# First attention of a convolution and attention kernel: one 64-column projection for queries and keys

## The chip, the cores and the metric

The kernel runs on one core of a Trainium2 chip. The metric is the device time of one execution in microseconds (us); lower is better. The core has a matrix engine (TensorE, PE in the profile; its weight loads are PEld), a vector engine (VectorE, DVE), a scalar engine (ScalarE, ACT), GpSimd (POOL) and SyncE (SP), which issues the DMAs. Each engine works off its own instructions in order, and they wait for each other by semaphores. TensorE writes to PSUM, which has 8 banks of 512 numbers on each of 128 partitions.

## The reference

Four images of 64 x 64 positions with 128 channels go through two layers. Layer 0 is a gated convolution block with one attention; layer 1 is an attention of four heads and a mixture of experts, each behind a normalisation. The change lies in layer 0:

```python
c1 = conv_same(elu(x), W1, b1)
c2 = conv_same(c1, W2, b2)
a, b = split(c2, 2)
c3 = a * sigmoid(b)
f = c3.reshape(B, N, C)                     # N = 4096, C = 128
q = f @ Wq + bq                             # 4 columns
k = f @ Wk + bk                             # 4 columns
v = f @ Wv + bv                             # 16 columns
dot = einsum('bnd,bmd->bnm', q, k) / 4
dot = dot - (1 - mask) * 1e10               # mask: strictly below the diagonal
e = exp(dot - max(dot)) * mask
atten = (e / (sum(e) + 1e-10)) @ v
x = x + c3 + tile(atten, 8) @ W3 + b3
```

## The kernel before

The four images are worked off one after the other, by a loop on each engine that the semaphore `s_batch` keeps in step. An image's 4096 positions are 8 chunks of 512 (`J = 8`), or 32 tiles of 128. Line numbers are those of the profile.

**Layer 0 in a chunk.** TensorE runs the first convolution for all chunks (line 1126), then the second chunk by chunk (`conv2`, line 1158: 9 taps for the gate half, 9 for the other). ScalarE takes the tanh (line 594), VectorE makes `c3` (`gated`, line 759). `project0(j)` then multiplies the chunk by the weights: queries (line 1142) into one PSUM bank, keys (line 1143) into another, and values (line 1145, four products of 128 positions by 16 columns) into bank 7. The queries and keys are kept as high and low parts so that one product with rounded operands (fp32r) is accurate: the weights of 4 columns are repeated four times to 16 columns, ScalarE makes a high-part copy of some of the 16 rows, the others masked to zero (`high0`, line 585, once for queries and once for keys), and VectorE subtracts that copy from the biased product (`split0`, line 766, queries to `q0`, keys to `k0`), then adds the bias to the values (line 770).

**The attention.** Ahead of a chunk's softmax its row maxima are taken: `max_tile` multiplies 128 queries by 512 keys into bank 0 or 1 (line 1184), and VectorE reduces it (lines 792 and 797). `shift_row` (line 1195) turns the maxima into a row in bank 7, partition 32, and `keep_shift` (line 810) copies it into `q0`, partition 32. `scores0` (line 1206) then makes the shifted scores in banks 2 and 3 (from the 34th pair on also in 4 and 5), ScalarE exponentiates (line 618), GpSimd masks the diagonal (line 505), and `values0` (line 1219) accumulates the products with the values in bank 6. `finish0` (line 1230) applies W3; `divide0` (lines 815 to 819) and `residual0` (lines 828 to 835) add the result to the residual, the latter from bank 7, where `to_tokens0` (line 1240) has transposed `c3`.

**The order.** It is written out by hand. TensorE's loop over chunk `j` and its key chunks `d` mixes scores, values and, by `fill`, the taps of the convolution of chunk `j + 3` and the maximum tiles of chunk `j + 2`; `fill0` distributes them over the loop when the program is built. At the end of chunk `j` come `project0(j + 3)`, `values0(j, j)` and `to_tokens0(j - 1)`. Projections 0 and 1 lie between convolutions 0, 1 and 2 ahead of that loop, projection 2 between the first two scores, and projection 3 at the end of chunk 0.

**Banks and their waits.** A chunk's second convolution uses banks 4 and 5 (2 and 3 for chunk 1). Queries and keys go to banks 0 and 1 for chunks 0 and 1 and to 5 and 4 for the others, where the convolution of the same chunk has just been read out:

```python
def query_key_banks(j):
    return (0, 1) if j < 2 else (5, 4)
```

Bank 7 is shared by the values, the shift row and the transposes. So `project0` waits for the shift's copy (`s_mput`, line 1138) and for the residual's read (`s_t0s`, line 1140), `shift_row` waits for the values to be stored (`s_v0`, line 1189), and so does `to_tokens0` (line 1236). The first tap of a convolution waits for the split of the chunk before it (`s_qk0s`, line 1157), as the bank is the same.

**Start.** SP issues 39 loads of weights and constants (line 414) as soon as GpSimd has cleared two of the targets (`s_zero`, lines 465 and 466, waited for in line 412), and then the first image's loads. GpSimd goes on to clear borders and operands (`prepare`, lines 471 to 483).

Of the kernel before, what the change touches and what calls it, by code (L numbers as in the profile page):

```python
# [12 lines left out]
P = 128  # L13
# [21 lines left out]
def constants():  # L35

    import numpy as np
    c = np.zeros((P, C_COLS), np.float32)
    p = np.arange(P)
    c[:, C_ID:C_ID + P] = np.eye(P)  # L40

    tri = np.where(p[None, :] < p[:, None], 0.0, -4.0e10)
    c[:, C_TRI + CH - P:C_TRI + CH] = tri
    c[:, C_TRI0:C_TRI0 + P] = tri

    c[0, C_TRI0] = 0.0

    c[DV::32, C_DEN] = 1.0

    c[0:16, C_MASK] = [(r // DQK) % 2 for r in range(16)]  # L50
    c[0:16, C_MASK + 1] = [r // (2 * DQK) for r in range(16)]
    c[p, C_HEAD + p // D] = 1.0
    c[:, C_DESC:C_DESC + E] = np.arange(E, 0, -1)
    return c
# [113 lines left out]
def query_key_banks(j):  # L168
    return (0, 1) if j < 2 else (5, 4)
# [6 lines left out]
def conv_hybrid_kernel(nc, a, consts, out):  # L176
    with ExitStack() as ctx:
# [13 lines left out]
        wq0 = sb("wq0", [P, 16])  # L191
        wk0 = sb("wk0", [P, 16])
        wv0 = sb("wv0", [P, DV])
        bqk0 = sb("bqk0", [16, 2])
        bqk0m = sb("bqk0m", [16, 2])
# [179 lines left out]
        for g in range(4):  # L375
            weight_loads += [
                (wq0[:, DQK * g:DQK * g + DQK], a["L0_conv_Wq"]),
                (wk0[:, DQK * g:DQK * g + DQK], a["L0_conv_Wk"]),
                (bqk0[DQK * g:DQK * g + DQK, 0:1], a["L0_conv_bq"].rearrange("(c o) -> c o", o=1)),
                (bqk0[DQK * g:DQK * g + DQK, 1:2], a["L0_conv_bk"].rearrange("(c o) -> c o", o=1)),  # L380
                (w3all[32 * g:32 * g + DV, :, :], a["L0_conv_W3"].rearrange("(h d) c -> d h c", d=DV)),
                (eb[32 * g:32 * g + E, g, :], a["L1_ffn_expert_b"]),
            ]
# [26 lines left out]
        def _(sp):  # L410

            sp.wait_ge(s_zero, 2)
# [51 lines left out]
        def _(pool):  # L464
            pool.memset(w3all[:, :, :], 0.0).then_inc(s_zero, 1)
            pool.memset(eb[:, :, :], 0.0).then_inc(s_zero, 1)

# [88 lines left out]
        def _(act):  # L556
            act.wait_ge(s_prep, PREP)
            act.sem_inc(s_batch, 1)
            with act.Fori(0, B) as b:
# [19 lines left out]
                def high0(j):  # L579

                    act.wait_ge(s_qk0, b * J + j + 1)
                    if j:
                        act.wait_ge(s_qk0s, b * J + j)
                    for s, bank in enumerate(query_key_banks(j)):
                        last = act.activation(work[0:16, 2 + s, :].bitcast(F32R), ps[0:16, bank, :], ACT.Identity,
                                              bias=bqk0m[:, s:s + 1], scale=con[0:16, C_MASK + s:C_MASK + s + 1])
                    last.then_inc(s_hm0, 1)
# [128 lines left out]
        def _(dve):  # L716
# [14 lines left out]
            dve.tensor_tensor(bqk0m[:, :], bqk0[:, :], con[0:16, C_MASK:C_MASK + 2], ALU.mult).then_inc(s_prep, 1)  # L731
# [3 lines left out]
            with dve.Fori(0, B) as b:  # L735
# [27 lines left out]
                def split0(j):  # L763
                    dve.wait_ge(s_hm0, b * J + j + 1)
                    for s, (dst, bank) in enumerate(zip((q0, k0), query_key_banks(j))):
                        last = dve.scalar_tensor_tensor(dst[0:16, j, :], ps[0:16, bank, :], bqk0[:, s:s + 1],  # L766
                                                        work[0:16, 2 + s, :], ALU.add, ALU.subtract)
                    last.then_inc(s_qk0s, 1)
                    dve.wait_ge(s_v0m, b * J + j + 1)
                    dve.tensor_tensor(v0[:, CT * j:CT * j + CT, 0:DV],  # L770
                                      ps[:, 7, 0:CT * DV].rearrange("p (t d) -> p t d", d=DV),
                                      bv0[:, :].unsqueeze(1).broadcast_to([P, CT, DV]), ALU.add).then_inc(s_v0, 1)
# [324 lines left out]
        def _(pe):  # L1097
# [5 lines left out]
            with pe.Fori(0, B) as b:  # L1103
# [28 lines left out]
                def project0(j):  # L1132
# [4 lines left out]
                    if j >= 2:  # L1137
                        pe.wait_ge(s_mput, b * J + j - (j > 2))
                    if j >= 5:
                        pe.wait_ge(s_t0s, b * J + j - 4)  # L1140
                    q, k = query_key_banks(j)
                    mm(ps[0:16, q, :], wq0[:, :], c3[:, j, :], start=True, stop=True)  # L1142
                    mm(ps[0:16, k, :], wk0[:, :], c3[:, j, :], start=True, stop=True).then_inc(s_qk0, 1)
                    for i in range(CT):
                        last = mm(ps[:, 7, DV * i:DV * i + DV], c3[:, j, P * i:P * i + P], wv0[:, :],
                                  start=True, stop=True)
                    last.then_inc(s_v0m, 1)

                def conv2(j, first, end):
                    for n in range(first, end):  # L1150
                        half, k = 1 - n // TAPS2, n % TAPS2
                        if n == 0:
# [3 lines left out]
                            if j > 2:  # L1156
                                pe.wait_ge(s_qk0s, b * J + j)
                        last = mm(ps[:, conv_bank(j) + half, :], w2[:, k, P * half:P * half + P],  # L1158
# [16 lines left out]
                def max_tile(j, m):  # L1175
# [3 lines left out]
                    if m == 0:  # L1179
                        pe.wait_ge(s_qk0s, b * J + max(j + 1, 2))  # L1180
                    if k >= 2:
# [5 lines left out]
                def shift_row(j):  # L1187
                    pe.wait_ge(s_mneg, b * J + j + 1)
                    pe.wait_ge(s_v0, b * J + (2 if j < 2 else min(j + 2, J)))
# [8 lines left out]
                def scores0(j, i):  # L1198
# [3 lines left out]
                    if n == ONE_BUFFER0 + 1:  # L1202
                        pe.wait_ge(s_qk0s, b * J + J)
                    for k in range(2):
# [29 lines left out]
                def to_tokens0(j):  # L1234
                    pe.wait_ge(s_mput, b * J + min(j + 3, J))
                    pe.wait_ge(s_v0, b * J + min(j + 2 + AHEAD, J))
# [277 lines left out]
```

## Time and profile before

| | |
|---|---|
| median of 3 runs | 4768.68 us |
| lowest and highest | 4767.32 and 4778.63 us |
| the profiled execution | 4776.55 us |
| span of its profile | 4774.8 us |
| mean granted TensorE clock, share of full | 0.952 |
| TensorE busy | 4322.5 us, 91% |
| VectorE busy | 3291.2 us, 69% |
| ScalarE busy | 2701.1 us, 57% |
| GpSimd busy | 599.0 us, 13% |

The span runs from the first to the last instruction that the profile shows. Busy times add up the instructions of an engine; a matmul's end is modelled, and matmuls of a stream overlap at their ends, so the distance from one start to the next says more than a duration. A product of two fp32 operands has two records for each matmul. In a timeline a row with "x8" holds eight instructions in a row, and the bracket gives the engine's idle time before them and what ended it. The granted clock is the share of TensorE's full 2.4 GHz that it was given; its two levels are 2.4 and 1.2 GHz, so 0.75 for a stretch means half of it at each.

### The profile page before, as it was taken

What the parts mean: (1) busy time and instruction counts of PE and PEld (TensorE: products, weight loads), DVE (VectorE), ACT (ScalarE), POOL (GpSimd) and SP (SyncE); (2) the same over time, 40 slices, a digit from 0 to 9 for tenths busy, and PEclk for the clock granted to TensorE, in tenths of its full rate; (3) what the DMA queues carried; (4) which work ended last, traced back from release to release, by engine and by line L of the source; (5) the groups of instructions that cost most, each with busy time, mean ns of one, the idle gap of its engine ahead of it and who ended that gap; (6) DMA issues with size and microseconds to landing.
All of it is one profiled execution on the core that took longest, in us unless ns stands there. A gap on an engine that the chain in (4) does not pass through costs nothing.

```text
span 4774.8 us, 64582 instructions
## 1 busy us (share of the span) xinstructions
PE 4322.5 (91%) x20768; PEld 1922.2 (40%) x20768; DVE 3291.2 (69%) x3874; ACT 2701.1 (57%) x3296; POOL 599.0 (13%) x367
## 2 busy tenths in 40 slices
PE   6997999997899799999789979999978997999997
PEld 3443433334344333333434433333343443333334
DVE  1355889996236589999613658999861465899986
ACT  1124788883113488888311338888831134888873
POOL 1002011012100200100310020011030002001103
PEclk9999999997999999999799999999979998999997
DMA  1002000001000200000100020000010002000000
GB/s 48 0 1 45 22 14 14 8 8 44 7 1 1 57 16 9 14 8 8 46 5 1 1 60 14 8 14 8 7 49 3 1 1 60 14 8 14 13 3 18
DMA packets 75799, 80.60 MB, mean 17 GB/s; under 512 B 12688, under 2 KB 56880, under 8 KB 75440
## 3 DMA queue, kind: packets, MB, share of 16 engines
q1 hardware_dynamic: 75440, 76.07, 6.7%
q8 instruction: 194, 3.18, 0.3%
q14 instruction: 165, 1.35, 0.1%
HBM read 17.30 MB, written 8.39 MB: 5 GB/s over the span
## 4 chain that ended last, share of the span: by engine, by line
PE 85%; DVE 7%; issue 3%; SPq 3%; ACT 1%; POOL 0%; DMA 0%; DVEq 0%; ACTq 0%; POOLq 0%
PE ps L1352 24%; PE ps L1362 21%; PE ps L1158 11%; PE ps L1126 6%; PE ps L1484 5%; PE ps L1372 3%; PE ps L1219 3%; PE ps L1184 3%; PE ps L1206 2%; SPq L440 2%; DVE mx L792 1%; DVE work L871 1%; PE ps L1461 1%; PE ps L1302 1%; PE ps L1142 1%
## 5 line engine op out<-in xcount | busy, mean ns | idle before, releaser
L680 ACT ACTIVATE prob<-ps 128x1024 f32<-128x1024 f32 x2048 | 1986.1, 1024 | 405.7 <-PE ps L1352 405.7
L982 DVE TENSOR_TENSOR psums<-psums,prob 128x2048 f32<-128x2048 f32 x704 | 1633.0, 2320 | 44.8 <-ACT prob L680 28.0
L1352 PE MATMUL ps<-qst,kst 97*128 97x512 f32 x4096 | 1234.8, 424 | 22.8 <-DMA qst<-hi 22.8
L1362 PE MATMUL ps<-prob,v 128*32 128x512 f32 x8192 | 1086.0, 604 | 11.7 <-issue 7.7
L1352 PEld LDWEIGHTS ps<-qst,kst 97*128 97x128 f32 x4096 | 696.2, 189 | 964.4 <-ACT prob L680 802.7
L618 ACT ACTIVATE prob<-ps 128x1024 f32<-128x1024 f32 x288 | 289.0, 1024 | 506.1 <-PE ps L1206 505.3
L1158 PE MATMUL ps<-c,w 128*128 128x512 f32 x1152 | 560.5, 606 | 5.0 <-DVE k L766 5.0
L978 DVE TENSOR_TENSOR psums<-prob 128x2048 f32<-128x2048 f32 x160 | 404.0, 2525 | 206.0 <-ACT prob L680 206.0
L792 DVE TENSOR_REDUCE mx<-ps 128x1 f32<-128x512 f32 x448 | 302.5, 690 | 164.7 <-PE ps L1184 162.6
L1184 PE MATMUL ps<-k,q 128*128 128x512 f32 (+2 forms) x576 | 344.0, 613 | 31.7 <-DVE mx L792 20.1
L1362 PEld LDWEIGHTS ps<-prob,v 128*32 128x32 f32 x8192 | 165.2, 108 | 409.1 <-issue 370.9
L1158 PEld LDWEIGHTS ps<-c,w 128*128 128x128 f32 x1152 | 216.6, 193 | 205.6 <-issue 191.1
L1126 PE MATMUL ps<-c,w 128*128 128x512 f32 x576 | 264.7, 617 | 33.8 <-DVE c L751 33.8
L527 POOL TENSOR_TENSOR work<-work 128x512 f32<-128x512 f32 x28 | 89.7, 3204 | 1610.7 <-DVE work L934 1610.7
L505 POOL TENSOR_SCALAR_AFFINE_SELECT prob<-prob 128x128 f32<-128x128 f32 (+3 forms) x128 | 55.1, 455 | 1483.2 <-ACT prob L618 1483.2
L1484 PE MATMUL ps<-ew,xhT 128*128 128x512 f32 x512 | 228.3, 599 | 0.0
L708 ACT ACTIVATE prob<-ps,psums 128x128 f32<-128x128 f32 x512 | 146.4, 369 | 114.7 <-PE ps L1484 114.7
L1206 PE MATMUL ps<-q,k 128*128 128x512 f32 x576 | 193.6, 427 | 11.1 <-ACT prob L618 11.1
L1302 PE MATMUL ps<-con,work 128*128 128x128 f32 x256 | 60.8, 385 | 141.8 <-DVE work L871 141.8
L1184 PEld LDWEIGHTS ps<-k,q 128*128 128x128 f32 x576 | 107.1, 189 | 189.9 <-DVE mx L792 100.8
L1126 PEld LDWEIGHTS ps<-c,w 128*128 128x128 f32 x576 | 111.1, 196 | 173.9 <-issue 141.6
L574 ACT ACTIVATE c<-ps,b 128x512 f32<-128x512 f32 x32 | 22.1, 689 | 260.8 <-PE ps L1126 260.8
(154 smaller groups left out, 3260.2 us busy)
## 6 DMA issues: line engine op xcount, KB each, us to landing
kst<-prob SPq DMA_DIRECT2D x192, 128.0 KB, 2.4
qst<-hi SPq DMA_DIRECT2D x256, 64.0 KB, 2.0
prob<-in_x SPq DMA_DIRECT2D x16, 512.0 KB, 6.1
qst<-lo SPq DMA_DIRECT2D x128, 64.0 KB, 2.0
out<-work SPq DMA_DIRECT2D x32, 256.0 KB, 2.3
w<-in_L_conv_W SPq DMA_DIRECT2D x4, 1152.0 KB, 9.1
w<-in_L_conv_W SPq DMA_DIRECT2D x4, 576.0 KB, 7.6
ew<-in_L_ffn_expert_w SPq DMA_DIRECT2D x1, 512.0 KB
```

The costliest lines, as they stand in the source:

```text
L618: act.activation(prob[:, n % RING, 0:2, :], ps[:, bank:bank + 2, :], ACT.Exp, scale=0.25).then_inc(s_e0, 1)
L680: act.activation(prob[:, kt % RING, 2 * h2:2 * h2 + 2, :], ps[:, bank:bank + 2, :], ACT.Exp, scale=float(P) ** -0.5).then_inc(s_e1, 1)
L792: ins = dve.tensor_reduce(mx[:, qt, c:c + 1], ps[:, m % 2, :], AX_X, ALU.max)
L978: dve.tensor_tensor(group, prob[:, (kt - 1) % RING, :, :], prob[:, kt % RING, :, :], ALU.add).then_inc(s_sum, 1)
L982: dve.tensor_tensor(group, group, prob[:, kt % RING, :, :], ALU.add).then_inc(s_sum, 1)
L1126: last = mm(ps[:, 2 + j % 2, :], w1[:, k, :], inner(c0, j, k // 3, k % 3), start=(k == 0), stop=(k == 8))
L1158: last = mm(ps[:, conv_bank(j) + half, :], w2[:, k, P * half:P * half + P], inner(c1, j, k // 3, k % 3), start=(k == 0), stop=(k == TAPS2 ...
L1184: mm(ps[:, k % 2, 0:w], q0[:, j, P * qt:P * qt + P], k0[:, c, 0:w], start=True, stop=True).then_inc(s_ms, 1)
L1206: last = mm(ps[:, pair_bank0(n) + k, :], k0[:, kt // CT, P * (kt % CT):P * (kt % CT) + P], q0[:, j, :], start=True, stop=True)
L1352: last = mm(ps[:, bank + i, :], kst[0:97, h, P * kt:P * kt + P], qst[0:97, c % 2, h, :], start=True, stop=True)
L1362: last = mm(ps[D * h:D * h + D, 6, :], v1[:, kt, D * h:D * h + D], prob[:, kt % RING, h, :], start=(kt == 0), stop=(kt == T - 1))
L1484: last = mm(ps[:, 2 * (t % 3) + half, :], xhT[:, P * t:P * t + P], ew[:, 4 * half:4 * half + 4, :], start=True, stop=True)
```

## The change

Queries and keys get one weight tile of 64 columns: queries in columns 0 to 15, keys in 32 to 47, zeros elsewhere. One matmul writes both into one bank (0 for chunks 0 and 1, else 5), queries on partitions 0 to 15 and keys on 32 to 47. One ScalarE activation makes the high parts of all 64 partitions, with the mask in one column. VectorE's split reads the keys from partition 32 and still writes them to partition 0 of `k0`. The values go to the other bank of the pair (1, else 4) and no longer to bank 7. The waits follow the banks. The weight tile and its bias are cleared by GpSimd before the loads, which stay the same in number.

```diff
-    c[0:16, C_MASK + 1] = [r // (2 * DQK) for r in range(16)]
+    c[32:48, C_MASK] = [r // (2 * DQK) for r in range(16)]
...
-def query_key_banks(j):
-    return (0, 1) if j < 2 else (5, 4)
+def query_key_bank(j):
+    return 0 if j < 2 else 5
+
+
+def value_bank(j):
+    return 1 if j < 2 else 4
...
-        wq0 = sb("wq0", [P, 16])
-        wk0 = sb("wk0", [P, 16])
+        wqk0 = sb("wqk0", [P, 64])
...
-            sp.wait_ge(s_zero, 2)
+            sp.wait_ge(s_zero, 4)
...
+            pool.memset(wqk0[:, :], 0.0).then_inc(s_zero, 1)
+            pool.memset(bqk0[:, :], 0.0).then_inc(s_zero, 1)
...
-                    for s, bank in enumerate(query_key_banks(j)):
-                        last = act.activation(work[0:16, 2 + s, :].bitcast(F32R), ps[0:16, bank, :], ACT.Identity,
-                                              bias=bqk0m[:, s:s + 1], scale=con[0:16, C_MASK + s:C_MASK + s + 1])
-                    last.then_inc(s_hm0, 1)
+                    act.activation(work[0:64, 2, :].bitcast(F32R), ps[0:64, query_key_bank(j), :], ACT.Identity,
+                                   bias=bqk0m[:, 0:1], scale=con[0:64, C_MASK:C_MASK + 1]).then_inc(s_hm0, 1)
...
-                    for s, (dst, bank) in enumerate(zip((q0, k0), query_key_banks(j))):
-                        last = dve.scalar_tensor_tensor(dst[0:16, j, :], ps[0:16, bank, :], bqk0[:, s:s + 1],
-                                                        work[0:16, 2 + s, :], ALU.add, ALU.subtract)
+                    for at, dst in ((0, q0), (32, k0)):
+                        last = dve.scalar_tensor_tensor(dst[0:16, j, :], ps[at:at + 16, query_key_bank(j), :],
+                                                        bqk0[at:at + 16, 0:1], work[at:at + 16, 2, :],
+                                                        ALU.add, ALU.subtract)
...
-                    if j >= 2:
-                        pe.wait_ge(s_mput, b * J + j - (j > 2))
-                    if j >= 5:
-                        pe.wait_ge(s_t0s, b * J + j - 4)
-                    q, k = query_key_banks(j)
-                    mm(ps[0:16, q, :], wq0[:, :], c3[:, j, :], start=True, stop=True)
-                    mm(ps[0:16, k, :], wk0[:, :], c3[:, j, :], start=True, stop=True).then_inc(s_qk0, 1)
+                    mm(ps[0:64, query_key_bank(j), :], wqk0[:, :], c3[:, j, :], start=True, stop=True).then_inc(s_qk0, 1)
                     for i in range(CT):
-                        last = mm(ps[:, 7, DV * i:DV * i + DV], c3[:, j, P * i:P * i + P], wv0[:, :],
+                        last = mm(ps[:, value_bank(j), DV * i:DV * i + DV], c3[:, j, P * i:P * i + P], wv0[:, :],
...
                def conv2(j, first, end):
...
                                 pe.wait_ge(s_qk0s, b * J + j)
+                                pe.wait_ge(s_v0, b * J + j)
...
                def max_tile(j, m):
...
                         pe.wait_ge(s_qk0s, b * J + max(j + 1, 2))
+                        pe.wait_ge(s_v0, b * J + max(j + 1, 2))
...
                def shift_row(j):
...
-                    pe.wait_ge(s_v0, b * J + (2 if j < 2 else min(j + 2, J)))
...
                def scores0(j, i):
...
                         pe.wait_ge(s_qk0s, b * J + J)
+                        pe.wait_ge(s_v0, b * J + J)
...
                def to_tokens0(j):
                     pe.wait_ge(s_mput, b * J + min(j + 3, J))
-                    pe.wait_ge(s_v0, b * J + min(j + 2 + AHEAD, J))
```

## Rows read from the trace of the kernel before

**Rows 1.** The page's chain of waits that ended last, shares by engine.
```profile
PE 85%; DVE 7%; issue 3%; SPq 3%; ACT 1%; POOL 0%; DMA 0%; DVEq 0%; ACTq 0%; POOLq 0%
```

**Rows 2.** Stretches: us, busy of PE, PEld, DVE, ACT, POOL, PEclk, DMA.
```profile
139.70:241.50 101.80, 91.90 (x282) 41.35 (x281) 40.82 (x91) 18.28 (x23) 3.44 (x8) 0.90 0.00 1
1327.70:1425.40 97.70, 88.90 (x282) 41.36 (x281) 40.83 (x91) 18.39 (x23) 3.44 (x8) 0.93 0.00 1
...
165.00:185.00 20.00, 17.21 (x47) 7.49 (x48) 7.76 (x16) 4.51 (x5) 1.72 (x4) 0.66 0.00 1
```

**Rows 3.** TensorE's waits over the span: us, times, longest us.
```profile
PE ps L1240 <- issue: 14.6, 12, 1.2
...
PE ps L1240 <- DVE v L770: 5.0, 4, 1.3
PE ps L1158 <- DVE k L766: 5.0, 4, 1.6
```

**Rows 4.** TensorE's timeline, chunk 5 of image 0: start us, us, operation.
```profile
271.31 1.03 PE L1142 MATMUL ps<-c,wq 128*16 128x512 f32 x2
272.18 1.02 PE L1143 MATMUL ps<-c,wk 128*16 128x512 f32 x2
273.13 1.06 PE L1145 MATMUL ps<-wv,c 128*128 128x16 f32 x8
274.13 1.06 PE L1219 MATMUL ps<-prob,v 128*32 128x512 f32 x8
276.41 0.63 PE L1240 MATMUL ps<-con,c 128*128 128x128 f32 x4 [1.21 <-issue]
276.79 0.71 PE L1206 MATMUL ps<-q,k 128*128 128x512 f32 x2
277.33 0.59 PE L1158 MATMUL ps<-c,w 128*128 128x512 f32 x1
```

**Rows 5.** ScalarE and VectorE timelines over the same stretch.
```profile
273.24 1.43 ACT L585 ACTIVATE work<-ps,bqk0m,con 16x512 fp32r<-16x512 f32 x2 [3.33 <-PE ps L1143]
...
274.78 0.74 DVE L766 SCALAR_TENSOR_TENSOR q<-ps,bqk,work 16x512 fp32r<-16x512 f32 x1 [2.23 <-ACT work L585]
275.44 0.73 DVE L766 SCALAR_TENSOR_TENSOR k<-ps,bqk,work 16x512 fp32r<-16x512 f32 x1
276.10 0.20 DVE L770 TENSOR_TENSOR v<-ps,bv 128x64 f32<-128x64 f32 x1
```

**Rows 6.** Groups by line and form: count, busy us, mean ns, idle before.
```profile
L585 ACT ACTIVATE work<-ps,bqk0m,con 16x512 fp32r<-16x512 f32 x64 | 45.9, 763 | 163.3 <-PE ps L1143 163.3
...
L1143 PE MATMUL ps<-c,wk 128*16 128x512 f32 x64 | 38.2, 684 | 0.0
```

**Rows 7.** VectorE's timeline around a copy that starts at partition 32.
```profile
217.66 1.13 DVE L819 SCALAR_TENSOR_TENSOR xt<-ps,rden,xt 128x128 f32<-128x128 f32 x4
218.81 0.68 DVE L810 CAST q<-ps 1x512 fp32r<-1x512 f32 x1
```

**Rows 8.** TensorE's timeline, chunk 2 of image 0, to the scores behind it.
```profile
174.42 1.70 PE L1143 MATMUL ps<-c,wk 128*16 128x512 f32 x2
176.05 1.07 PE L1145 MATMUL ps<-wv,c 128*128 128x16 f32 x8
...
178.79 0.91 PE L1206 MATMUL ps<-q,k 128*128 128x512 f32 x2 [1.11 <-ACT prob L618]
```

**Rows 9.** TensorE's timeline, chunk 3 of image 0, to the convolution tap behind it.
```profile
203.06 1.89 PE L1142 MATMUL ps<-c,wq 128*16 128x512 f32 x2
204.74 1.90 PE L1143 MATMUL ps<-c,wk 128*16 128x512 f32 x2
...
207.48 0.71 PE L1206 MATMUL ps<-q,k 128*128 128x512 f32 x2
209.76 5.37 PE L1158 MATMUL ps<-c,w 128*128 128x512 f32 x8 [1.57 <-DVE k L766]
```

**Rows 10.** Groups by line and form: a GpSimd memset of 64 columns.
```profile
L473 POOL MEMSET c<- 128x64 f32 x10 | 2.3, 227 | 0.0
```

More of the change, by code:

```diff
@@ L190, in conv_hybrid_kernel @@
         b2h = sb("b2h", [P, 1])
-        wq0 = sb("wq0", [P, 16])
-        wk0 = sb("wk0", [P, 16])
+        wqk0 = sb("wqk0", [P, 64])
         wv0 = sb("wv0", [P, DV])
-        bqk0 = sb("bqk0", [16, 2])
-        bqk0m = sb("bqk0m", [16, 2])
+        bqk0 = sb("bqk0", [64, 1])
+        bqk0m = sb("bqk0m", [64, 1])
         bv0 = sb("bv0", [P, DV])
@@ L376, in conv_hybrid_kernel @@
             weight_loads += [
-                (wq0[:, DQK * g:DQK * g + DQK], a["L0_conv_Wq"]),
-                (wk0[:, DQK * g:DQK * g + DQK], a["L0_conv_Wk"]),
+                (wqk0[:, DQK * g:DQK * g + DQK], a["L0_conv_Wq"]),
+                (wqk0[:, 32 + DQK * g:32 + DQK * g + DQK], a["L0_conv_Wk"]),
                 (bqk0[DQK * g:DQK * g + DQK, 0:1], a["L0_conv_bq"].rearrange("(c o) -> c o", o=1)),
-                (bqk0[DQK * g:DQK * g + DQK, 1:2], a["L0_conv_bk"].rearrange("(c o) -> c o", o=1)),
+                (bqk0[32 + DQK * g:32 + DQK * g + DQK, 0:1], a["L0_conv_bk"].rearrange("(c o) -> c o", o=1)),
                 (w3all[32 * g:32 * g + DV, :, :], a["L0_conv_W3"].rearrange("(h d) c -> d h c", d=DV)),
@@ L730, in _ @@
             dve.scalar_tensor_tensor(bqkv_abs[:, :], bqkv[:, :], -1.0, bqkv[:, :], ALU.mult, ALU.max).then_inc(s_prep, 1)
-            dve.tensor_tensor(bqk0m[:, :], bqk0[:, :], con[0:16, C_MASK:C_MASK + 2], ALU.mult).then_inc(s_prep, 1)
+            dve.tensor_tensor(bqk0m[:, :], bqk0[:, :], con[0:64, C_MASK:C_MASK + 1], ALU.mult).then_inc(s_prep, 1)
             dve.wait_ge(s_prep, PREP)
@@ L770, in split0 @@
                     dve.tensor_tensor(v0[:, CT * j:CT * j + CT, 0:DV],
-                                      ps[:, 7, 0:CT * DV].rearrange("p (t d) -> p t d", d=DV),
+                                      ps[:, value_bank(j), 0:CT * DV].rearrange("p (t d) -> p t d", d=DV),
                                       bv0[:, :].unsqueeze(1).broadcast_to([P, CT, DV]), ALU.add).then_inc(s_v0, 1)
```

## The prediction

> **What bounds the kernel now.** I read the chain of waits first: TensorE holds 85% of it, VectorE 7% [rows 1]. Any edit is therefore worth what it gives TensorE's queue, in the stretch where it lies. The edit lies in the first attention, once per image, 32 chunk projections in all. I next read that stretch by windows, from the first projection to the first return to tokens: 101.8 us in image 0, with TensorE busy 91.9, VectorE 40.8 and ScalarE 18.3 [rows 2]. So TensorE sets the pace here, and VectorE and ScalarE count only where TensorE waits for them. The mean granted clock of the stretch is 0.90, and 0.66 in the twenty microseconds from 165: part of that is at 1.2 GHz instead of 2.4. Image 1 does the same work in 97.7 us at 0.93 [rows 2]; images 2 and 3 repeat image 0. The difference of 4.1 us is clock, and it is the noise of this case.
>
> Then I read TensorE's list of waits for the lines that the edit touches. The return to tokens (L1240) stands still 16 times, for 14.6 + 5.0 = 19.6 us, four times an image at 1.21 to 1.26 us; the first tap of a convolution (L1158) waits four times, 5.0 us together, for the keys [rows 3]. The timeline shows what the sixteen are. In chunk 5 the values' product starts at 274.13 and is issued by about 275.2, and the transposes start at 276.41 [rows 4]; the values are stored from 276.10 to 276.30 [rows 5]. The page calls this "issue", but its end is the values' semaphore (`s_v0`, L1236), about 0.1 us after the store. That wait exists only because values and tokens share bank 7.
>
> **Part by part.** *One projection matmul less.* L1142 and L1143 are two records each; the second pair starts 0.87 us after the first [rows 4]. The new matmul has 64 output columns instead of 16 but streams the same 512 positions, so I price it as L1142: 0.87 us is saved per chunk, 27.8 us over 32. Its weight load is longer. The eight loads of 128 columns at L1145 pass in 1.00 us with their short products [rows 4], 0.125 each, so two loads fully uncovered would cost 0.25 per chunk, 8 us in all; a longer load excludes a gain, so the bounds are 0 and 8. I take 0: the preceding matmul covers a load, as it does now between one pair and the next; if that cover is gone, the 8 us are the price.
>
> *One high-part copy less.* ScalarE needs 1.43 us for two copies [rows 5], 763 ns for one [rows 6]. One copy of 64 partitions has the same 512 elements a partition, so I take 0.76 and the chain to VectorE shortens by 0.67. That ScalarE time is idle otherwise and counts only through the chain.
>
> *The split.* Its three VectorE instructions now read partitions 0, then 32, then 0. Before, each starts before the last has ended: queries to end of values is 1.52 us, from 274.78 to 276.30 [rows 5]. Next to a copy that begins at partition 32 there is no such overlap: the instruction before ends at 218.79 and the copy starts at 218.81 [rows 7]. No row has an instruction that reads at 32 and writes at 0. I bound the split by 1.52 (as now) and by 2.46 (the same joints without overlap, 0.74 + 0.73 + 0.20 + 0.06 = 1.73, and the moved instruction at twice its 0.73), and take 1.73, nearest to the copy's row.
>
> The Trainium skill, VectorE: DVE Perf Modes, section "Two Vector instructions with no wait between them", speaks against the change here: an instruction that reads another quadrant than the last reader is held until all earlier ones have finished. By that rule the split takes 1.73, without it 1.52; if all of the 0.21 lay on the path the sum would be 6.7 us smaller. The copy's row agrees: 218.79 to 218.81, no overlap.
>
> *Waits that go.* With values in bank 1 or 4, `project0` no longer waits for the shift (L1138) or tokens (L1140), `shift_row` and `to_tokens0` no longer for values (L1189, L1236). Only L1236 shows as time. *Waits that come:* `s_v0` before the first tap (L1157), the first maximum tile (L1180) and one pair of scores (L1203). Queued behind the tap on TensorE is all of its fill.
>
> Is the tap late in chunks 4 to 6? In chunk 5 the pair from 271.31 is drained at 272.34 [rows 4]; copy to 273.13, split to about 274.9, semaphore 275.0. TensorE meanwhile: pair to 272.18, values 1.00, product 1.00, transposes 0.38, scores 0.54 [rows 4] bring the tap to 275.1. It fits by 0.1 us. VectorE's next job, the token residual, starts right after, earlier by as much as the transposes. In chunk 7 no tap follows. So in **chunks 4 to 7** each saves 0.87 plus the stall: 4 x 0.87 + 19.6 / 4 = 8.4 us an image.
>
> **Chunks 0 and 1** lie in unbroken convolution: 2 x 0.87 = 1.7. **Chunk 2**: the second pair holds the queue from 174.42 to 176.05 at the low clock, 1.63; the scores at 178.79 wait for an exponential that stands behind the copies [rows 8]. Both move up with the pair, and I take 1.55. **Chunk 3**: the pair from 203.06 is drained at 204.95; copy to 205.76, split to 207.53, tap at 207.65 instead of 209.76 [rows 9]: 2.1, with TensorE still waiting somewhat.
>
> Sum: 8.4 + 1.7 + 1.55 + 2.1 = 13.75 an image, 55 in all. Chunks 2 and 3 lie at the low clock. If that clock ends at the same moment as now, the work that moves up is slowed in its turn and their 3.65 halves: 11.9 an image, 48. I take the middle, 51.3. The start gives a little back: two more GpSimd memsets stand ahead of the first weight DMA on SP's queue, and of GpSimd's own clearing. One of 64 columns has 227 ns [rows 10], so between nothing and 2 x 0.227 = 0.45 us, taken as 0.3. The number of weight DMAs is unchanged, and the clearing is needed long after. Net 51.0.
>
> The profiled execution took 4776.55 us (span 4774.8), 7.87 above the median of 4768.68. Against its own time the sum gives 4725.6, on the median's footing **4717.7**.
>
> **The rivals.**
> *The stalls return (0.16).* The split turns out near 2.46, or a new wait takes L1240's place: the tap's slack is 0.1 us, so 0.73 more a split shows at once. For: no row has such an instruction. Against: nothing but partitions changes. If every stall came back only the 27.8 us of matmul stay: 4741.
>
> *The clock helps (0.12).* With less waiting the dip after 165 may vanish in images 0, 2 and 3, as in image 1: 3 x 4.1 = 12 more, 4705. For: image 1 shows it can. Against: TensorE is busy only 17.2 of the 20 us from 165 [rows 2], and most of what it waits for there is not in the edit.
>
> *Nothing comes through (0.06).* If VectorE set the end of each chunk, shorter TensorE work would only wait longer: 4769. Against: VectorE is busy 40.8 of 101.8 [rows 2].
>
> *Slower (0.04).* Thinner TensorE work in chunks 2 and 3 keeps the granted clock low to the end of the stretch. Each microsecond of full-clock work that falls to 1.2 GHz costs one more. From 185 to the stretch's end are 56.5 us, at the stretch's busy share (91.9 of 101.8) 51 us of work an image, 204 in all: 4768.7 - 51 + 204 = 4922. It decides from (51 + 14) / 4 = 16 us of extra slowed work an image. Against: image 1, same work, has less low clock, not more.
>
> **How the numbers follow.** Forecast as summed: 0.62. A change under 0.3%, 14 us, is about what a measurement here cannot tell from none. The forecast and the first two rivals are all faster by more: 0.62 + 0.16 + 0.12 = 0.90; same 0.06; slower 0.04. The forecast's own bounds are 48 to 55 us with up to 8 for weight loads and some 4 us an image of clock either way; the range 4695 to 4745 takes in both faster rivals' times and leaves out two in ten.
>
> **What would show it.** Right: one projection line with 64 records, one copy in 32 instances of about 0.76; no wait at the transposes; keys starting at least 0.74 after queries; chunk 5's first pair to tap in 3.8 us instead of 6.0; each of the stretches of [rows 2] shorter by 5.7 (chunks 2 and 3 halved) to 7.5 us (1.7 + 1.55 + 2.1 + 2.1). Wrong: a wait of a microsecond at the first tap named after VectorE, a projection pair far above 0.87, or a lower granted clock in these stretches.

## The result and the profile after

The changed kernel took **4716.75 us** (median of 4 runs, 4712.34 to 4720.12) beside 4772.17 us for the kernel before in the same session: a ratio of 0.9882 with a 95% interval of 0.9865 to 0.99. The prediction was 4717.7, range 4695 to 4745. The profiled execution took 4720.02 us with a span of 4718.2, 56.6 less than before, at the same mean clock of 0.952. That the total is so close is partly luck. Profiled execution against profiled execution (4776.55 and 4720.02) the change gave 56.5 us where 51.0 had been forecast: two terms are wrong, and they cancel only in part. The rest of the closeness comes from the step to the median. The prediction took off 7.87 us for the distance of the profiled execution from the median; the changed kernel's lies only 3.27 above its own.

To split the 56.6 us, I read from TensorE's timeline, in each image, the start of the first projection and the start of the last return to tokens. The four stretches between them add up to 1139.1 us before and 1091.0 after: **48.1 us** are in the first attention, for which 51.3 had been forecast. The other 8.5 are outside it, where the change edits nothing.

TensorE's waits in the changed kernel, answering to [rows 3] (us in all, times, longest):

```profile
PE ps L1194 <- DVE q L814: 7.9, 4, 2.3
...
PE ps L1157 <- DVE v L774: 1.3, 1, 1.3
```

The return to tokens (now L1239) has no row any more: its 19.6 us are gone. The first tap (L1157) waits once for the values, where it waited four times for the keys. The wait for the exponentials (L1206) is as before, 11.1 us in 16 times, and the shift row's wait for VectorE (L1194) rose from 5.8 to 7.9 us; it returns below.

Chunk 5 of image 0 on TensorE, answering to [rows 4] (start us, us, operation):

```profile
264.22 1.07 PE L1141 MATMUL ps<-c,wqk 128*64 128x512 f32 x2
265.22 1.06 PE L1143 MATMUL ps<-wv,c 128*128 128x16 f32 x8
266.22 1.06 PE L1219 MATMUL ps<-prob,v 128*32 128x512 f32 x8
267.21 0.66 PE L1239 MATMUL ps<-con,c 128*128 128x128 f32 x4
267.63 0.71 PE L1206 MATMUL ps<-q,k 128*128 128x512 f32 x2
268.17 1.89 PE L1157 MATMUL ps<-c,w 128*128 128x512 f32 x4
```

From the projection to the tap there is not one bracket, that is, no wait: 3.95 us, where it was 6.02. ScalarE and then VectorE over the same stretch, answering to [rows 5]:

```profile
265.33 0.77 ACT L589 ACTIVATE work<-ps,bqk0m,con 64x512 fp32r<-64x512 f32 x1 [2.51 <-PE ps L1141]
```
```profile
266.21 0.74 DVE L769 SCALAR_TENSOR_TENSOR q<-ps,bqk,work 16x512 fp32r<-16x512 f32 x1 [0.76 <-ACT work L589]
266.96 0.74 DVE L769 SCALAR_TENSOR_TENSOR k<-ps,bqk,work 16x512 fp32r<-16x512 f32 x1
267.73 0.22 DVE L774 TENSOR_TENSOR v<-ps,bv 128x64 f32<-128x64 f32 x1
```

One copy of 0.77 us, and a split of 1.74 us from 266.21 to 267.95. Keys start 0.75 after queries and values 0.77 after keys, each just when the instruction before has ended; the starts were 0.66 apart before.

The groups by line, answering to [rows 6]:

```profile
L1141 PE MATMUL ps<-c,wqk 128*64 128x512 f32 x64 | 38.9, 693 | 5.7 <-DVE c L762 5.7
```
```profile
L589 ACT ACTIVATE work<-ps,bqk0m,con 64x512 fp32r<-64x512 f32 x32 | 24.8, 773 | 131.0 <-PE ps L1141 130.9
```

64 records of 693 ns instead of 128, and 32 copies instead of 64. The stretches from the first projection to the first return, in the order of the images, answering to [rows 2] (us, busy PE, PEld, DVE, ACT, POOL, granted clock, DMA share, GB/s):

```profile
139.40:234.40 95.00, 87.52 (x272) 41.98 (x271) 41.01 (x90) 14.49 (x17) 3.42 (x8) 0.89 0.00 1
1313.10:1406.20 93.10, 85.16 (x271) 41.23 (x270) 40.94 (x90) 14.48 (x17) 3.42 (x8) 0.93 0.00 1
2485.00:2576.20 91.20, 82.83 (x272) 39.81 (x271) 41.01 (x90) 14.48 (x17) 3.43 (x8) 0.94 0.00 1
3654.40:3750.10 95.70, 87.77 (x272) 42.48 (x271) 40.99 (x90) 14.49 (x17) 3.42 (x8) 0.89 0.00 1
```

They are shorter by 6.8, 4.6, 10.6 and 6.1 us, 28.1 in all. And the rest, from the first to the last return:

```profile
234.40:413.80 179.40, 170.33 (x763) 80.64 (x760) 101.88 (x239) 73.64 (x78) 12.98 (x25) 0.99 0.00 1
...
2576.20:2754.00 177.80, 168.76 (x763) 79.88 (x760) 101.88 (x240) 73.65 (x78) 13.00 (x25) 1.00 0.00 1
```

Images 1 and 3 are like image 0. This part was 184.0 long; it gives 4.5 us in three images and 6.2 in image 2. The 1.6 between them are clock. Two windows of six microseconds on the same work of chunk 6, in images 0 and 2:

```profile
300.00:306.00 6.00, 6.00 (x26) 3.28 (x26) 3.88 (x11) 2.39 (x3) 0.00 (x0) 0.72 0.00 0
2641.80:2647.80 6.00, 6.00 (x35) 2.65 (x34) 4.23 (x15) 2.40 (x3) 0.00 (x0) 1.00 0.01 3
```

The first runs partly at 1.2 GHz (0.72), although TensorE is busy throughout, and has 26 records where the other has 35. The kernel before has no such dip there; its whole part from the first to the last return in image 0:

```profile
241.50:425.44 183.94, 171.25 (x764) 80.38 (x765) 100.79 (x237) 75.04 (x80) 13.00 (x25) 1.00 0.00 1
```

**Outside the first attention.** Each image ends its second attention with two products of the last probabilities by the values, 16 records. Before, in image 0 (L1362; sums L1372):

```profile
1081.73 1.47 PE L1362 MATMUL ps<-prob,v 128*32 128x512 f32 x9 [1.43 <-ACT prob L680]
1084.48 0.63 PE L1362 MATMUL ps<-prob,v 128*32 128x512 f32 x4 [1.28 <-issue]
```

After nine records TensorE stands still with no releaser: 1.28, 1.53, 1.53 and 1.80 us in the four images, each time at the tenth record. After:

```profile
1069.33 1.92 PE L1361 MATMUL ps<-prob,v 128*32 128x512 f32 x16 [1.21 <-ACT prob L683]
```

All 16 go in one run, in every image. From the last scores (L1352, now L1351) to the next normalisation's transposes (L1302, now L1301) it was 28.16, 28.42, 28.08 and 28.84 us, and is 26.51, 26.51, 26.41 and 26.51: **7.6 us**, nearly all that lies outside, and 6.1 of it are those four pauses. My theory: a place in TensorE's program where its instructions come late, which the shorter program has moved out of the way.

### The profile page after: what moved, and what is told of

Read it like the earlier page. It is cut to its first block, busy times and chain, and to the rows that moved or that the text cites. A ratio compares the mean times of both kernels' runs of the same rounds, so it can differ in the third digit from the quotient of the medians.

```text
span 4718.2 us, 64400 instructions
## 1 busy us (share of the span) xinstructions
PE 4295.9 (91%) x20704; PEld 1920.9 (41%) x20704; DVE 3296.6 (70%) x3874; ACT 2677.9 (57%) x3264; POOL 598.3 (13%) x369
## 4 chain that ended last, share of the span: by engine, by line
PE 85%; DVE 7%; SPq 4%; issue 2%; ACT 1%; POOL 0%; DMA 0%; DVEq 0%; ACTq 0%; POOLq 0%
PE ps L1351 24%; PE ps L1361 21%; PE ps L1157 11%; PE ps L1130 6%; PE ps L1483 5%; PE ps L1371 3%; PE ps L1219 3%; PE ps L1184 3%; SPq L443 2%; PE ps L1206 2%; DVE mx L796 1%; PE ps L1460 1%; DVE work L875 1%; PE ps L1301 1%; PE ps L1141 1%
## 5 line engine op out<-in xcount | busy, mean ns | idle before, releaser
L1351 PE MATMUL ps<-qst,kst 97*128 97x512 f32 x4096 | 1234.1, 423 | 19.6 <-DMA qst<-hi 19.1
L1351 PEld LDWEIGHTS ps<-qst,kst 97*128 97x128 f32 x4096 | 695.1, 189 | 961.5 <-ACT prob L683 803.6
L1157 PE MATMUL ps<-c,w 128*128 128x512 f32 x1152 | 561.3, 607 | 1.3 <-DVE v L774 1.3
L1157 PEld LDWEIGHTS ps<-c,w 128*128 128x128 f32 x1152 | 216.5, 193 | 203.8 <-issue 189.9
L1206 PE MATMUL ps<-q,k 128*128 128x512 f32 x576 | 196.5, 432 | 11.1 <-ACT prob L621 11.1
L1301 PE MATMUL ps<-con,work 128*128 128x128 f32 x256 | 60.3, 383 | 142.2 <-DVE work L875 142.2
```

What stands on the lines that cost most here:

```text
L1206: last = mm(ps[:, pair_bank0(n) + k, :], k0[:, kt // CT, P * (kt % CT):P * (kt % CT) + P], q0[:, j, :], start=True, stop=True)
L1351: last = mm(ps[:, bank + i, :], kst[0:97, h, P * kt:P * kt + P], qst[0:97, c % 2, h, :], start=True, stop=True)
```

## The experiments

All ran beside the kernel before, and a ratio is to that. "Stretches" is the sum over the images from first projection to last return. The six kernels below whose first attention is exactly the changed one's (the profile above, c1, e4, e8, e9, e10) lie between 1084.5 and 1094.7. They differ in the granted clock and by up to two microseconds in waits; this is the scatter of that column, and the kernel before was profiled once.

| kernel | median us | ratio, 95% interval | stretches us |
|---|---|---|---|
| changed | 4716.75 | 0.9882 (0.9865 to 0.99) | 1091.0 |
| c1, the same again | 4714.61 | 0.9877 (0.986 to 0.9893) | 1094.7 |
| e1, two matmuls of 32 columns | 4725.32 | 0.9892 (0.9875 to 0.9908) | 1090.8 |
| e2, two copies | 4736.36 | 0.9917 (0.9901 to 0.9934) | 1103.9 |
| e3, tokens wait for values | 4729.17 | 0.9905 (0.9889 to 0.9922) | 1099.4 |
| e4, 32 increments, image start | 4751.33 | 0.9948 (0.9931 to 0.9964) | 1092.0 |
| e5, values back in bank 7 | 4726.97 | 0.9901 (0.9884 to 0.9917) | 1099.1 |
| e6, second shift in bank 6 | 4702.64 | 0.9857 (0.9841 to 0.9874) | 1069.2 |
| e7, merged matmul twice | 4748.16 | 0.9948 (0.9931 to 0.9965) | 1113.8 |
| e8, 32 increments, covered | 4726.87 | 0.9905 (0.9889 to 0.9922) | 1084.5 |
| e9, 40 increments, covered | 4725.26 | 0.9895 (0.9878 to 0.9911) | 1089.4 |
| e10, 64 increments, covered | 4719.19 | 0.9883 (0.9865 to 0.9901) | 1088.9 |

**e1: two matmuls.** The merged matmul is cut in two halves that go to the same bank, on different partitions.

```diff
-mm(ps[0:64, query_key_bank(j), :], wqk0[:, :], c3[:, j, :], ...)
+mm(ps[0:32, query_key_bank(j), :], wqk0[:, 0:32], c3[:, j, :], ...)
+mm(ps[32:64, query_key_bank(j), :], wqk0[:, 32:64], c3[:, j, :], ...)
```

> The projection is two matmuls of 32 columns again, into the two halves of the one bank; one copy and the new waits stay. Theory (TensorE's queue sets the pace): each chunk's projection is 0.87 us longer and no wait hides it, so an image's stretch from its first projection to its last return to tokens is about 7 us longer than the changed kernel's (269 to 275) and the whole about 28 us longer, near 4745 us. Rival (the gain came from the waits alone, the matmul was hidden): no change, near 4717. Third theory, on the program's supply: TensorE's program is about as long as before the change again, so the pause of 1.3 to 1.8 us in the last values of the second attention, which went with the change, comes back: another 5 to 7 us, outside the stretch.

The stretches are 1090.8 us: the theory of a longer path missed. No change in the stretches is what the rival had said, but not for its reason, as TensorE's timeline of e1 shows:

```profile
231.36 0.62 PE L1141 MATMUL ps<-c,wqk 128*32 128x512 f32 x1 [0.81 <-DVE c L762]
231.37 0.62 PE L1142 MATMUL ps<-c,wqk 128*32 128x512 f32 x1
231.82 0.59 PE L1141 MATMUL ps<-c,wqk 128*32 128x512 f32 x1
231.82 0.59 PE L1142 MATMUL ps<-c,wqk 128*32 128x512 f32 x1
```

The halves run side by side, 0.01 us apart. So this was no undoing of the merge: before, queries and keys both went to partitions 0 to 15, of two banks, and ran one after the other. What the merge frees is therefore one pass over the 512 positions, and two matmuls on different partitions free it as well. The third theory held: the few microseconds by which e1 is longer are the pause at the end of the second attention, which is back (L1362: 6.5 us in 5 times, one of them ahead of the 16 records).

**e7: the merged matmul twice**, to the same place, since e1 left its price open.

```diff
+mm(ps[0:64, query_key_bank(j), :], wqk0[:, :], c3[:, j, :], start=True, stop=True)
 mm(ps[0:64, query_key_bank(j), :], wqk0[:, :], c3[:, j, :], ...)
```

> The merged matmul is issued twice to the same place; nothing else changes. Theory (TensorE's queue sets the pace, a 512-column matmul costs its own time): 0.82 to 0.87 us a chunk, at the low clock twice that for chunks 2 and 3, so 26 to 34 us over the 32 chunks; 4743 to 4751, and up to 8 more if the tail of the second attention gets its pause back by the 32 further instructions. Rival (the matmul's time is hidden behind VectorE and ScalarE, and the gain came from the other edits): under 10 us, 4717 to 4727.

4748.16, 33.5 over c1 in the same session and within the theory's total, but with the help of the pause at the end of the second attention, which is back here too (6.7 us in five times). The stretches are 22.8 us longer than in the changed kernel's profile and 19.1 than in c1's, under the 26 that the theory gave as least; against the whole scatter of that column it is 19 to 29. The rival had under 10 in all. In chunk 5 the second matmul starts 0.91 us after the first (264.43 and 265.34) and the tap follows 4.82 us after the first projection, 0.87 more than in the changed kernel. TensorE's queue sets the pace; a matmul of 512 positions costs its own time.

**e2: two copies**, one for queries' and one for keys' partitions, each still over 512 positions.

```diff
-act.activation(work[0:64, 2, :].bitcast(F32R), ps[0:64, query_key_bank(j), :], ...)
+for at in (0, 32):
+    last = act.activation(work[at:at + 32, 2, :].bitcast(F32R), ps[at:at + 32, query_key_bank(j), :], ...)
```

> The high parts are made by two copies of 32 partitions again; the one matmul stays. Theory: the chain to the values' store is 0.67 us longer, and the first tap behind it had 0.1 to 0.3 us to spare, so the taps of chunks 4 to 6 show a wait named after VectorE of 0.4 to 0.6 us each, about 2 us an image, 6 to 9 in all: near 4725. Rival (ScalarE is idle here and its time costs nothing): no new wait, near 4717.

The ratio rises by 0.0035 against the changed kernel's first session, some 17 us, and the stretches by 12.9. The wait is where the theory put it, at the first tap behind the values, and no other new one of this size comes:

```profile
PE ps L1160 <- DVE v L777: 9.7, 14, 2.0
```

So the values' new place makes the tap wait for copy and split together; the merged copy is what keeps the tap free. The total of 4736.36 is above the 4725 that I expected. That it cost more than this wait goes with the clock: in chunk 5 of image 0 the product behind the values (L1222) took 1.94 us instead of 1.06.

**e3: the return to tokens waits for the values** as before, with nothing else moved.

```diff
 def to_tokens0(j):
...
+    pe.wait_ge(s_v0, b * J + min(j + 2 + AHEAD, J))
```

> Only the wait for the values ahead of the return to tokens is put back, as it was before the change; the banks stay apart. Theory: the transposes of chunks 1 to 4 wait for the store of the values, which ends about 0.75 us after TensorE is ready, so 16 waits of 0.7 to 0.9 us come back at the transposes, 11 to 14 us in all: near 4729. Rival (with one matmul and one copy the values are in time anyway): no wait, near 4717.

Two rows for that line of e3:

```profile
PE ps L1240 <- issue: 8.5, 11, 0.8
...
PE ps L1240 <- DVE v L774: 3.3, 4, 0.8
```

11.8 us in 15 waits, as expected. The stretches are 8.4 us longer than in the changed kernel's profile, a difference that the scatter of that column could make by itself, so the waits are the evidence. A row "issue" with the wait that was put there by hand is the answer to how [rows 3] had to be read: its end is the values' semaphore.

**e5: values back in bank 7**, with all waits that they had there, while the merged matmul and copy stay. **c1** and **e6** ran in the same session.

```diff
-last = mm(ps[:, value_bank(j), DV * i:DV * i + DV], ...)
+last = mm(ps[:, 7, DV * i:DV * i + DV], ...)
...
```

> The changed kernel itself once more, beside the three that follow. Every theory: a ratio of 0.988 +- 0.002 to the kernel before, a sum over the four images of first projection to last return to tokens within 1088 to 1094 us (1091.0 in its first profile). The point of it is the tail of the second attention: if the shorter path there (26.4 to 26.5 us from the last scores to the norm's transposes, 28.1 to 28.8 in the kernel before) belongs to the program and not to one execution, it is 26.4 to 26.6 again in all four images. Rival: chance of the execution; then some images show 28 us.

c1 agrees with the changed kernel in its time, and all 16 records at the end of the second attention go in one run in all four images again (26.2 to 26.5 us from the last scores to the transposes). Its stretches are 0.7 us above the upper bound that I gave, at a mean clock of 0.950.

> One matmul and one copy as in the changed kernel, but the values go back to bank 7 with every wait that the kernel before had for it; the new waits go. Theory (the values' move is worth the stall of 19.6 us at the returns to tokens, less what the clock takes back): the return to tokens waits again, about 16 times and 12 to 20 us together, the sum of first projection to last return over the images is 1103 to 1111 us (1091.0 with the move). Total 4728 to 4737. Rival (the merged matmul alone gives most of it, the stall only hid other waits): the sum stays within 1095 us and the total within 4722.

4726.97 against 4714.61 for c1, 12.4 us. The return waits again, but for 11.1 us, not 19.6 (7.8 in ten times and 3.3 in four), and the stretches at 1099.1 are under what I expected. The merged matmul and copy alone had already taken 8.5 us of the stall. In chunk 5 of image 0 VectorE has stored the values 3.75 us after the first projection's start, where it was 4.99 in the kernel before: one matmul and one copy fewer stand ahead of it. TensorE is ready for the transposes 3.06 us after that start instead of 3.89, by the matmul alone. So it is the copy that shrinks the wait. What moving the values is worth is the rest: 11.1 us by this wait and 12.4 by the medians, but only 8.1 by the stretches (4.3 against c1's), which scatter by as much.

**e6: the second chunk's maxima in bank 6**, which nothing uses then, so that their transposes need not wait for VectorE's copy of the first chunk's.

```diff
-dve.tensor_copy(q0[32:33, j, :], ps[32:33, 7, :]).then_inc(s_mput, 1)
+dve.tensor_copy(q0[32:33, j, :], ps[32:33, 6 if j == 1 else 7, :]).then_inc(s_mput, 1)
...
-    if j == 1:
-        pe.wait_ge(s_mput, b * J + 1)
...
-    last = mm(ps[32:33, 7, P * i:P * i + P], mneg[:, j % 2, i:i + 1], ident, ...)
+    last = mm(ps[32:33, 6 if j == 1 else 7, P * i:P * i + P], mneg[:, j % 2, i:i + 1], ident, ...)
```

> The maxima of the second chunk go to bank 6, which no one uses then, so that their transposes no longer wait for VectorE's copy of the first chunk's (7.9 us in four waits in the changed kernel's trace). Theory: that wait lies on TensorE's path and most of it comes back, 1.0 to 1.9 us an image, 4 to 7.5 together, part of it at the low clock: 4709 to 4713. Rival (the convolution taps that follow wait for something else, or the clock takes it back): 4715 to 4718 with a wait of 1 to 2 us an image at a later line.

4702.64 (4699.27 to 4708.66), 12 us below c1, whose runs are 4712.73 to 4722.86: the theory's direction, and more than it allowed. TensorE in the changed kernel, then in e6:

```profile
164.28 1.49 PE L1194 MATMUL ps<-con,mneg 128*1 128x128 f32 x8
167.60 1.87 PE L1194 MATMUL ps<-con,mneg 128*1 128x128 f32 x8 [1.83 <-DVE q L814]
169.40 1.22 PE L1206 MATMUL ps<-q,k 128*128 128x512 f32 x2
170.54 1.54 PE L1141 MATMUL ps<-c,wqk 128*64 128x512 f32 x2
...
175.63 1.06 PE L1157 MATMUL ps<-c,w 128*128 128x512 f32 x1
```
```profile
164.29 3.40 PE L1192 MATMUL ps<-con,mneg 128*1 128x128 f32 x16
167.61 0.85 PE L1204 MATMUL ps<-q,k 128*128 128x512 f32 x2
168.40 1.07 PE L1141 MATMUL ps<-c,wqk 128*64 128x512 f32 x2
...
172.70 0.59 PE L1157 MATMUL ps<-c,w 128*128 128x512 f32 x1
```

The tap comes 2.93 us earlier, for a wait of 1.83: the projection takes 1.07 instead of 1.54 us. Windows of the two kernels, the clock third from the end:

```profile
165.00:168.00 3.00, 1.17 (x7) 0.44 (x6) 2.32 (x6) 0.00 (x0) 0.00 (x0) 0.50 0.00 0
168.00:171.00 3.00, 3.00 (x10) 1.41 (x9) 0.68 (x1) 0.35 (x1) 0.00 (x0) 0.50 0.00 0
...
177.00:180.00 3.00, 3.00 (x7) 1.43 (x6) 0.69 (x1) 0.00 (x0) 0.00 (x0) 0.77 0.00 0
```
```profile
165.00:168.00 3.00, 3.00 (x14) 1.72 (x13) 2.60 (x7) 0.00 (x0) 0.00 (x0) 0.51 0.00 0
168.00:171.00 3.00, 3.00 (x14) 1.42 (x13) 1.09 (x2) 1.78 (x2) 0.64 (x2) 1.00 0.00 0
```

In e6 TensorE works without a gap there and is at 2.4 GHz from 168 on; in the changed kernel it stands still from 165.77 to 167.60, stays at 1.2 GHz to 171 and partly to 180, and is at full clock only then. The whole part up to the first return is 89.0 or 89.1 us in every image, against 91.2 to 95.7: 356.1 in all for 375.0. Of these 18.9 us, 7.9 are the wait, and I put the other 11 down to the clock behind it; the size is uncertain, as the five other profiles of the changed first attention have 370.5 to 381.8 here. The remaining 2.9 of the 21.8 by which e6's stretches are shorter lie in the later dip, which image 0 alone still has.

**e4, e8, e9, e10: where the pause lies.** Semaphore increments that nobody reads lengthen TensorE's program by a known number of instructions per image. All images run the same code in a loop. In e4 they stand at the image's start; in e8 to e10 where TensorE then waits some 14 us for the normalisation. The edit of e8:

```diff
 pe.wait_ge(s_t0s, b * J + J)
+for _ in range(32):
+    pe.sem_inc(s_none, 1)
```

> 32 semaphore increments that nobody waits for stand at the start of each image in TensorE's program, where it waits for the image anyway; nothing else changes. Theory on the program's supply: the pause of 1.3 to 1.8 us that the kernel before had in the last values of the second attention depends on where that code lies, and 32 instructions is about what the change took out; the pause comes back in each image, 5 to 7 us, and the stretch of the first attention stays as in the changed kernel. Rival (the pause went because of the clock or of the earlier stages): no pause, near 4717.

The pause is back (6.4 us in five times), but e4 costs more than that: the first transposes start 5.2 us later (33.01 for 27.77), 0.16 us for each increment, so the cover that I had counted on was not there. Hence e8, with the increments elsewhere:

> 32 semaphore increments that nobody reads, put on TensorE's queue in each image where it waits some 14 us for the normalisation before the second attention, so that their own time (about 0.16 us each, 5.3 an image) is covered. Theory (the tail of the second attention pauses by where its instructions lie in TensorE's program): the sum of first projection to last return stays 1088 to 1094, the tail shows TensorE's pause without a releaser again, 1.3 to 1.8 us an image, 28 us instead of 26.5 from the last scores to the norm's transposes, and the total is 4722 to 4727. Rival (the tail's pause comes from the first attention's timing or from the first attention's own edits): the tail stays at 26.5 us and the total within 4715 to 4719. Third way: the increments are not covered, and the total is 15 to 25 us longer with the span between normalisation and second attention longer by 4 to 5 us an image.

> 40 increments instead of 32 at the same covered place. Theory (a fixed position in TensorE's program costs a pause if it falls into the last values' product of the second attention, which follows the jump over the code for the other case; a record there is two instructions, load and product): with 32 the pause stood after 12 of the 16 records in all four images, so 8 more instructions put it after 8 of 16, about 1.1 to 1.8 us each; total 4722 to 4731, as with 32. Rival (the pause belongs to what the last scores or the exponential leave behind): it stays after 12, or moves from image to image.

> 64 increments at the same covered place. Theory (fixed position in TensorE's program): 32 more instructions than the first pad move the position 16 records up, ahead of the 16 records of the last values' product, into code that is jumped over: no pause without a releaser inside the product, 26.3 to 26.6 us from last scores to the norm's transposes, and a total of 4712 to 4721 although twice as much was added. Rival (more instructions, more pause): the pause is still there, total 4725 or more.

The last product in image 0 of e8, e9 and e10:

```profile
1067.50 1.91 PE L1363 MATMUL ps<-prob,v 128*32 128x512 f32 x12 [1.24 <-ACT prob L683]
1070.46 0.62 PE L1363 MATMUL ps<-prob,v 128*32 128x512 f32 x2 [1.05 <-issue]
```
```profile
1070.13 1.07 PE L1363 MATMUL ps<-prob,v 128*32 128x512 f32 x8 [1.06 <-ACT prob L683]
1073.09 1.06 PE L1363 MATMUL ps<-prob,v 128*32 128x512 f32 x8 [1.89 <-issue]
```
```profile
1070.34 1.92 PE L1363 MATMUL ps<-prob,v 128*32 128x512 f32 x16 [1.41 <-ACT prob L683]
```

With 32 increments the pause comes after 12 records, with 40 after 8, in all four images of each; with 64 there is none, and 26.1 to 26.5 us from the last scores to the transposes. The increments were covered: in e10, as in the changed kernel, TensorE's wait ahead of the normalisation's transposes ends 14.35 us after its last work in image 0. e1, e4 and e7 also execute 32 instructions an image more than the changed kernel, in three other ways, and in all four images of each the pause comes after 12 records, as in e8. Eight instructions move it by four records, as a record is two instructions (a weight load and a product). The kernel before fits on the same scale: its program has 16 records more per image (20768 against 20704 over four images), 32 instructions, and e5, which has the old waits, executes 24 instructions more than the changed kernel (64424 against 64400), 6 an image. That is 38, six more than 32, three records earlier than 12: after 9, as its row shows. By the same count the place lies, in the changed kernel itself, 16 records beyond the twelfth, in the projection that follows, where TensorE waits 4.24 us for VectorE anyway.

Two sizes I missed: the pause is up to 2.2 us in e9, above the 1.8 that I gave, and e8's stretches were below the lower bound.

What the place is, a row of e10's page suggests, on a queue that carries instructions; for the changed kernel, e8, e9 and the kernel before the same queue has 194 packets.

```profile
q8 instruction: 190, 3.11, 0.3%
```

One packet fewer per image, of 3.11 MB / 190 = 16.4 KB, although the program is longer. I read it so: the boundary between two blocks of instructions has moved into code that is jumped over. Right ahead of the last product stands the jump over the code for the general case. The packed traces, read packet by packet, bear this out. In all 13 of them this queue's packets are 16,384 bytes each and start at least 8.8 us apart, but for seven pairs that start 3.0 to 4.2 us apart: four just behind that jump, one an image, and three where the loop goes back for the next image. All 24 pauses (four images of the kernel before, e1, e4, e7, e8 and e9) end 2.2 to 2.8 us after the second packet of such a pair has started. The Trainium skill says of this (Runtime: NRT & Kernel Launch, section "Instruction fetch mechanics") that instructions come in blocks of 16 KiB fetched ahead in order, that crossing a boundary is mostly hidden, and that a taken branch out of the blocks at hand stalls. The packets agree with the size, and the pairs with the branch. The runs add that the next boundary is not hidden when it comes shortly behind such a jump: 1.05 to 2.21 us.

## Why the prediction was right, and where not

**The bound: right.** TensorE's queue sets the pace in this stretch. e7 doubles one matmul there and pays for it on TensorE: 0.91 us from its first to its second in chunk 5, and the tap 0.87 us later.

**The matmul: mis-sized a little.** The step took the distance of the two projections, 0.87 us. What counts is projection to values, 1.82 before [rows 4] and 1.00 now: 0.82, so 26.2 us over 32 instead of 27.8. The weight load is longer (148 ns, where the two before had 96 and 108) and costs nothing to be seen, as taken.

**The copy and the split: right.** 0.77 us and 1.74 us, for 0.76 and 1.73. Keys start 0.75 and values 0.77 us after the instruction before, no longer 0.66. The held reader that the Trainium skill states (VectorE: DVE Perf Modes, section "Two Vector instructions with no wait between them") agrees with this. The longer split cost nothing on TensorE, since the tap fits, by 0.22 us here (values stored at 267.95, tap at 268.17), for the 0.1 that had been worked out. e2 shows that the fit needs the merged copy.

**The stall: right in sum, wrongly shared.** All 19.6 us went, but the prediction put them down to the values' bank alone. By e5, 8.5 of them go with the merge, through its shorter copy, and the bank takes the other 11.

**Chunks 2 and 3: right.** Pair to tap in chunk 2 went from 6.75 to 5.09 us, 1.66 for 1.55; in chunk 3 from 6.70 to 4.78, 1.9 for 2.1. The part up to the first return gave 28.1 us where the prediction's terms make 26.1 (51.3 less three of the four late chunks, 25.2). The sum hides the images, of which two lie outside the 5.7 to 7.5 us that were given for one (4.6 and 10.6), and the six profiles of this code scatter: by them the part gave 21 to 33 us.

**Chunks 5 to 7: the step that failed inside the stretch.** Each was to give 2.1 us, 25.2 in all; measured are 19.9. Image 2 gave 6.2 for the three, as forecast. The other images lost 1.6 each, 4.8 together, to a dip of the clock in chunk 6 that had not been there. The prediction let the clock move work only in chunks 2 and 3, and left the rest to its range. Why the dip comes in three images of four is not settled; in c1 only two of four lost 0.9. All six profiles of this code stay below the 25.2, at 18 to 23.

**The start: within the scatter.** Taken as 0.3 us lost; the first projection came 0.27 earlier, but over the runs above with nothing changed ahead of it, it moves from 138.7 to 140.5.

**Work that the change does not touch: missed.** That the first attention is the only place where anything changes was the prediction's silent assumption. 7.6 us came from the end of the second attention, by a shorter program alone. The row was there to be read in TensorE's list of waits before:

```profile
PE ps L1362 <- issue: 7.7, 5, 1.8
```

Four of the five are the pauses; the fifth lies ahead of the 16 records. With these 7.6 us the sum of terms is 58.6 against 56.6 measured. Without them 51.0 is 5.6 short, and it would be 8.8 short had the stretch itself not been put too high by 3.2.

**The rivals.** Stalls that return: the split stayed short and no wait took their place. The clock that helps: not reliably. Image 2 gave 10.6 us where images 0 and 3 gave 6.8 and 6.1, about the 4.1 that the rival named, but in c1 no image shows it (94.7 to 95.8 us up to the first return). e6 shows that it is to be had, and that what holds it down is a wait that the edit left, as the prediction had argued against that rival. Nothing, and slower: neither.

## What to carry to other kernels

Ask of a merged instruction what it frees on the engine that sets the pace, and then check that the chain which it shortens elsewhere still fits: here a fifth of a microsecond decided whether the saved matmul came through. Before a dip of the clock is taken as fixed, look for the wait that stands in it: here taking away some 2 us of it per image gave back, in the profiles compared, nearly three more by the clock. And when time goes missing or turns up where nothing was edited, look for a pause without a releaser behind a jump: a change of program length ahead of it in the loop can move it in or out.

## What the runs showed of the hardware

- Two fp32 matmuls of 32 columns into different partitions of one bank ran side by side, starts 0.01 us apart, and cost together what one of 64 columns costs: in chunk 5 of image 0 the next product starts 0.98 us after them (e1), and 1.00 in the changed kernel.
- Shortly behind a jump TensorE stopped for 1.05 to 2.21 us, at a place that moved by one record for every two instructions added (e8, e9), each time until 2.2 to 2.8 us after a packet of 16,384 bytes had started on an instruction queue. With 64 added instructions the pause was gone that 32 had brought back (4719.19 against 4726.87 us, in two sessions, with overlapping intervals).
- A semaphore increment on TensorE took about 0.16 us where nothing covered it (e4: 5.2 us for 32).
